# Reciprocals of an attention kernel moved to ScalarE as Ln and Exp, and the graph bias scaled once

## The diff under test

1. The reciprocals of k's and q's RMS norm (`Sqrt` on ScalarE, then reciprocal on VectorE) become `Ln` and then `Exp` with a scale of -0.5, both on ScalarE.
2. The reciprocal of the softmax denominator (VectorE) becomes `Ln` and then `Exp` with a scale of -1, both on ScalarE.
3. The graph scale is multiplied into rk where rk leaves PSUM (one instruction in place of the copy). The per-head scaled copies of rq and rk, made on VectorE before each head, are gone, and the bias products read rq and rk directly.

```diff
@@ k stage @@
                 def f_r1(e):
-                    e.activation(rowf[:, 0:512], ps[2][:, :], AF.Sqrt,
+                    e.activation(rowf[:, 0:512], ps[2][:, :], AF.Ln,
                                  bias=cstS[:, C_EPSRMS:C_EPSRMS + 1],
                                  scale=cstS[:, C_INV_D:C_INV_D + 1])
                 op("scalar", f_r1, (sPE, v_dmm))
                 ps2_free = (sAC, flush("scalar"))
                 def f_r3(e):
-                    e.reciprocal(rowf[:, 512:1024], rowf[:, 0:512])
-                op("vector", f_r3, ps2_free)
-                v_r3 = flush("vector")
+                    e.activation(rowf[:, 512:1024], rowf[:, 0:512], AF.Exp,
+                                 scale=cstS[:, C_NEGH:C_NEGH + 1])
+                op("scalar", f_r3)
+                v_r3 = flush("scalar")
...
@@ rk leaves PSUM @@
+                if kind == "rk":
+                    gcol = 3 if idx == 0 else idx
+                    def f_ev(e, bank=bank, dst_o=dst_o, gcol=gcol):
+                        e.tensor_scalar(ar[:, dst_o:dst_o + 512], bank[:, :],
+                                        gsS[:, gcol:gcol + 1], None, ALU.mult)
+                    op("vector", f_ev, (sPE, v_mm), (sDV, v_gs))
...
@@ q stage @@
                 def f_r1(e, sqslot=sqslot):
-                    e.activation(sqslot, ps[2][:, :], AF.Sqrt,
+                    e.activation(sqslot, ps[2][:, :], AF.Ln,
...
                 def f_r3(e, rs_o=rs_o, sqslot=sqslot):
-                    e.reciprocal(fst[:, rs_o:rs_o + 512], sqslot)
-                op("vector", f_r3, ps2_free, rs_free[hh % 3])
-                v_r3 = flush("vector")
-                sqr_free[hh % 2] = (sDV, v_r3)
+                    e.activation(fst[:, rs_o:rs_o + 512], sqslot, AF.Exp,
+                                 scale=cstS[:, C_NEGH:C_NEGH + 1])
+                op("scalar", f_r3, rs_free[hh % 3])
+                v_r3 = flush("scalar")
+                sqr_free[hh % 2] = (sAC, v_r3)
...
-                        op("vector", f_qraw, (sDV, v_r3))
+                        op("vector", f_qraw, (sAC, v_r3))
...
@@ start of a head of attention @@
-                v_rqs = 0
-                if h < HG:
-                    gcol = 3 if h < SYM else h // 4
-                    def f_rqs(e, h=h, jo=jo, gcol=gcol, sc=sc):
-                        e.tensor_scalar(ar[jo:jo + 32, AM_RQS:AM_RQS + 512],
...
-                        if h < SYM:
-                            e.tensor_scalar(ar[jo:jo + 32, AM_RKS:AM_RKS + 512],
...
-                    op("vector", f_rqs, rqs_free, (sDV, v_gs), qT_free[hh])
-                    v_rqs = flush("vector")
...
                     v_sc = pe(f_qk, sc_ps_free[par], qT_free[hh],
-                              (sDV, v_rqs) if h < HG else (sDV, 0),
                               inc=(h >= HG))
...
@@ end of a head of attention @@
                 def f_rd1(e):
-                    e.reciprocal(rowf[:, 512:1024], ps[2][:, :])
-                op("vector", f_rd1, (sPE, v_avden), rdn_free[0])
-                ps2_free = (sDV, flush("vector"))
+                    e.activation(xtb[:, 512:1024], ps[2][:, :], AF.Ln)
+                op("scalar", f_rd1, (sPE, v_avden))
+                ps2_free = (sAC, flush("scalar"))
+                def f_rd2(e):
+                    e.activation(rowf[:, 512:1024], xtb[:, 512:1024], AF.Exp,
+                                 scale=cstS[:, C_NEG1:C_NEG1 + 1])
+                op("scalar", f_rd2, rdn_free[0])
+                v_rd2 = flush("scalar")
                 def f_aT(e, h=h, avb=avb):
...
-                op("vector", f_aT, ps2_free)
+                op("vector", f_aT, (sAC, v_rd2))
```

More of the change, by code:

```diff
@@ L59, in build @@
     d_b1 = nc.dram_tensor("b1r", [128, 16], F32, kind="ExternalInput").ap()
-    d_cst = nc.dram_tensor("cst", [128, 8], F32, kind="ExternalInput").ap()
+    d_cst = nc.dram_tensor("cst", [128, 10], F32, kind="ExternalInput").ap()
     d_onesc = nc.dram_tensor("onesc", [128, 1], BF16, kind="ExternalInput").ap()
@@ L66, in build @@
     d_out = nc.dram_tensor("outT", [E, S], F32, kind="ExternalOutput").ap()
-    C_NEGC, C_EPSLN, C_EPSRMS, C_INV_E, C_INV_D, C_HALF, C_ZERO, C_ONE = range(8)
+    C_NEGC, C_EPSLN, C_EPSRMS, C_INV_E, C_INV_D, C_HALF, C_ZERO, C_ONE, \
+        C_NEGH, C_NEG1 = range(10)
     KT_O = 0
@@ L145, in build @@
     rbf = EC(nc.sbuf_tensor("rbf", [1, 512], BF16))
-    cstS = EC(nc.sbuf_tensor("cstS", [128, 8], F32))
+    cstS = EC(nc.sbuf_tensor("cstS", [128, 10], F32))
     qnwS = EC(nc.sbuf_tensor("qnwS", [128, 2], F32))
@@ L324, in f_kraw @@
                                     rowf[:, 512:1024], ALU.mult)
-                op("vector", f_kraw, (sDV, v_r3))
+                op("vector", f_kraw, (sAC, v_r3))
                 v_kraw = flush("vector")
@@ L353, in build, with f_ev @@
                 dst_o = (RSQ_O if kind == "rq" else RSK_O) + idx * S + tc * 512
-                def f_ev(e, bank=bank, dst_o=dst_o):
-                    e.tensor_copy(ar[:, dst_o:dst_o + 512], bank[:, :])
-                op("vector", f_ev, (sPE, v_mm))
+                if kind == "rk":
[4 more added lines that the diff above has]
+                    op("vector", f_ev, (sPE, v_mm), (sDV, v_gs))
+                else:
+                    def f_ev(e, bank=bank, dst_o=dst_o):
+                        e.tensor_copy(ar[:, dst_o:dst_o + 512], bank[:, :])
+                    op("vector", f_ev, (sPE, v_mm))
                 psum_free[par] = (sDV, flush("vector"))
@@ L402, in build @@
     y1st_free = [(sST, 0), (sST, 0)]
-    rqs_free = (sPE, 0)
     ps3_free = (sDV, 0)
@@ L553, in build @@
                 jo = 32 * (h % 4)
-                v_rqs = 0
-                if h < HG:
-                    gcol = 3 if h < SYM else h // 4
-                    def f_rqs(e, h=h, jo=jo, gcol=gcol, sc=sc):
-                        e.tensor_scalar(ar[jo:jo + 32, AM_RQS:AM_RQS + 512],
-                                        ar[jo:jo + 32, RSQ_O + (h // 4) * S + sc * 512:
-                                           RSQ_O + (h // 4) * S + sc * 512 + 512],
-                                        gsS[jo:jo + 32, gcol:gcol + 1], None, ALU.mult)
-                        if h < SYM:
-                            e.tensor_scalar(ar[jo:jo + 32, AM_RKS:AM_RKS + 512],
-                                            ar[jo:jo + 32, RSK_O + (h // 4) * S + sc * 512:
-                                               RSK_O + (h // 4) * S + sc * 512 + 512],
-                                            gsS[jo:jo + 32, gcol:gcol + 1], None, ALU.mult)
-                    op("vector", f_rqs, rqs_free, (sDV, v_gs), qT_free[hh])
-                    v_rqs = flush("vector")
                 av_q = []
@@ L584, in build, with f_b1m @@
                         issym = h < SYM
-                        def f_b1m(e, bank=bank, h=h, jo=jo, tt=tt, issym=issym):
+                        def f_b1m(e, bank=bank, h=h, jo=jo, tt=tt, issym=issym,
+                                  sc=sc):
                             return e.matmul(bank[:, :],
@@ L588, in f_b1m @@
                                                RSK_O + (h // 4) * S + (tt + 1) * 128],
-                                            ar[jo:jo + 32, AM_RQS:AM_RQS + 512],
+                                            ar[jo:jo + 32, RSQ_O + (h // 4) * S + sc * 512:
+                                               RSQ_O + (h // 4) * S + sc * 512 + 512],
                                             start=False, stop=(not issym),
@@ L593, in build, with f_b2m @@
                         if issym:
-                            def f_b2m(e, bank=bank, h=h, jo=jo, tt=tt):
+                            def f_b2m(e, bank=bank, h=h, jo=jo, tt=tt, sc=sc):
                                 return e.matmul(bank[:, :],
@@ L597, in f_b2m @@
                                                    RSQ_O + (h // 4) * S + (tt + 1) * 128],
-                                                ar[jo:jo + 32, AM_RKS:AM_RKS + 512],
+                                                ar[jo:jo + 32, RSK_O + (h // 4) * S + sc * 512:
+                                                   RSK_O + (h // 4) * S + sc * 512 + 512],
                                                 start=False, stop=True,
@@ L654, in build @@
                 rdn_free[0] = (sDV, v_aTf)
-                rqs_free = (sPE, sPE.n)
                 emit_spills([1, 2, 3, 3][sc] if S == 2048 else 8)
@@ L859, in _host_inputs @@
     base["b1r"] = np.ascontiguousarray(np.asarray(L0_ffn_bias1, f32).reshape(16, 128).T)
-    cst = np.zeros((128, 8), f32)
+    cst = np.zeros((128, 10), f32)
     cst[:, 0] = -NEGC
@@ L868, in _host_inputs @@
     cst[:, 7] = 1.0
+    cst[:, 8] = -0.5
+    cst[:, 9] = -1.0
     base["cst"] = cst
```

## What the kernel has to compute

```python
xn = _layernorm(x)                                    # x: (8, 2048, 2048) f32
# attention: 16 heads of 128, 4 kv heads, 12 heads with a graph bias of rank 32
q = _rms_norm(xn @ Wq.T, q_norm_w); k = _rms_norm(xn @ Wk.T, k_norm_w); v = xn @ Wv.T
q, k = _rope(q, k)
Rq, Rk = xn @ Wrq.T, xn @ Wrk.T                       # (B, 12, S, 32)
bias = einsum('bhsr,bhtr->bhst', Rq, Rk)
bias[:, :4] = (bias[:, :4] + bias[:, :4].transpose(0, 1, 3, 2)) * 0.5
bias = bias * graph_scale[None, :, None, None]        # heads 12 to 15: no bias
attn = softmax(where(causal, q @ k.T / sqrt(128) + bias, min))
y1 = (attn @ v) @ Wo.T
# ffn on the same xn, hidden size 8192
y2 = gelu(xn @ W0.T + b0) @ W1.T + b1
return x + y1 + y2
# _rms_norm(x, w) = x * rsqrt(mean(x * x) + 1e-6) * w
```

## Where the time went without the edit

| what | value |
|---|---|
| time, median of 2 runs (lowest, highest) | 5905.74 us (5871.55, 5939.93) |
| the profiled execution, its time / span of its slowest core | 5870.4 us / 5868.7 us |
| PE busy | 3930.6 us (67%) |
| PEld busy (weight loads, overlap PE) | 1366.2 us (23%) |
| DVE (VectorE) busy | 1208.1 us (21%) |
| ACT (ScalarE) busy | 830.3 us (14%) |
| POOL (GpSimd) busy | 458.2 us (8%) |

### Its profile

One profiled execution on the slowest core, in us unless ns is written; L12 is line 12 of the kernel. 1 busy time (PEld: TensorE's weight loads), 2 busy tenths in 40 slices (PEclk: granted clock), 3 DMA queues, 4 the chain that ended last, 5 costly groups with the idle time before them and its releaser, 6 DMA issues.

```text
span 5868.7 us, 42558 instructions; the slowest of 8 cores (5830.4 to 5868.7 us)
## 1 busy us (share of the span) xinstructions
PE 3930.6 (67%) x14112; PEld 1366.2 (23%) x14112; DVE 1208.1 (21%) x1373; ACT 830.3 (14%) x1201; POOL 458.2 (8%) x548
## 2 busy tenths in 40 slices
PE   1357644445555656445657556799899889988988
PEld 1112111112111211111211111233333333333333
DVE  5542133422223232232131231100000000000000
ACT  1100011110111211212112213311001001100100
POOL 0000002120111201102101101100000000000000
PEclk9868565567566775666765666999999999999999
DMA  2201323243232413313512312244544554454454
GB/s 89 72 22 58 108 72 122 72 156 116 82 108 75 164 48 111 136 68 134 176 45 77 129 61 93 72 137 148 165 150 140 162 161 139 148 167 149 139 162 150
DMA packets 176455, 672.17 MB, mean 115 GB/s; under 512 B 22002, under 2 KB 30322, under 8 KB 152178
## 3 DMA queue, kind: packets, MB, share of 16 engines
q1 hardware_dynamic: 108146, 400.98, 21.9%
q10 hardware_dynamic: 36864, 159.40, 8.2%
q0 software_dynamic: 31232, 109.07, 4.7%
HBM read 560.32 MB, written 109.05 MB: 114 GB/s over the span
## 4 chain that ended last, share of the span: by engine, by line
PE 45%; DMA 30%; DVE 13%; issue 5%; ACT 3%; POOLq 3%; DVEq 1%; ACTq 0%; SPq 0%; POOL 0%
DMA wcbb<-wbf 16%; PE ps L723 12%; PE ps L750 7%; PE ps L480 6%; DMA wcbf<-w 5%; DVE fst L506 4%; PE ps L575 4%; PE ps L586 4%; DMA wbf<-wcbb 3%; PE ps L623 3%; PE ps L294 3%; DMA wcbf<-wv 3%; POOLq L130 3%; PE ps L630 3%; DVE rowf L645 2%
## 5 line engine op out<-in xcount | busy, mean ns | idle before, releaser
L750 PE MATMUL ps<-ar,wcbb 128*128 128x512 bf16 x4096 | 923.9, 381 | 142.6 <-DMA wcbb<-wbf 134.5
L723 PE MATMUL ps<-xnT,wcbb 128*128 128x512 bf16 x4096 | 913.6, 379 | 69.5 <-DMA wcbb<-wbf 59.0
L575 PE MATMUL ps<-ar 128*128 128x512 bf16 x640 | 348.6, 549 | 552.4 <-DVEq L130 489.4
L604 ACT ACTIVATE ar<-ps,cstS 128x512 bf16<-128x512 f32 x640 | 439.7, 687 | 1274.3 <-PE ps L586 661.5
L750 PEld LDWEIGHTS ps<-ar,wcbb 128*128 128x128 bf16 x4096 | 386.9, 98 | 679.6 <-issue 256.8
L723 PEld LDWEIGHTS ps<-xnT,wcbb 128*128 128x128 bf16 x4096 | 386.4, 98 | 596.7 <-issue 171.5
L767 DVE SCALAR_TENSOR_TENSOR fst<-ps,b1S,ar 128x512 f32<-128x512 f32 x64 | 48.1, 751 | 2009.0 <-PE ps L750 1750.5
L645 DVE RECIPROCAL rowf<-ps 128x512 f32<-128x512 f32 x64 | 214.9, 3358 | 1167.8 <-PE ps L630 1167.8
L480 PE MATMUL ps<-xnT,wcbb 128*128 128x512 bf16 x1024 | 359.0, 527 | 143.5 <-DMA wcbb<-wbf 75.7
L623 PE MATMUL ps<-ar 128*128 128x512 bf16 x640 | 333.6, 521 | 146.7 <-POOLq L130 146.4
L613 POOL TENSOR_TENSOR ar<-ar,maskS 128x512 bf16<-128x512 bf16 x256 | 294.0, 1149 | 1423.8 <-ACTq L130 1368.4
(11 more groups left out here) (71 smaller groups left out, 1779.7 us busy)
## 6 DMA issues: line engine op xcount, KB each, us to landing
wcbb<-wbf SPq DMA_DIRECT2D x608, 512.0 KB
wcbf<-w ACTq DMA_DIRECT2D x128, 1024.0 KB, 5.2
wbf<-wcbb POOLq DMA_DIRECT2D x160, 512.0 KB, 3.6
wcbf<-x SPq DMA_DIRECT2D x16, 1024.0 KB
wcbf<-wv SPq DMA_DIRECT2D x64, 256.0 KB
wcbf<-wq SPq DMA_DIRECT2D x16, 1024.0 KB
wcbf<-wo SPq DMA_DIRECT2D x16, 1024.0 KB
xtb<-xT ACTq DMA_DIRECT2D x64, 256.0 KB, 3.9
```

Of the source, the lines that this page charges most:

```text
L575: return e.matmul(bank[:, :], ar[:, KT_O + g * S + tt * 128: KT_O + g * S + (tt + 1) * 128], ar[:, QT_O + hh * 512:QT_O + hh * 512 + 512], ...
L604: e.activation(ar[:, PB_O + slot * 512:PB_O + (slot + 1) * 512], bank[:, :], AF.Exp, bias=cstS[:, C_NEGC:C_NEGC + 1])
L723: return e.matmul(bank[:, :], wcbb[:, slot * 2048 + ec * 128: slot * 2048 + (ec + 1) * 128], xnT[:, ec * S + sc * 512: ec * S + sc * 512 + ...
L750: return e.matmul(bank[:, :], wcbb[:, slot * 2048 + i * 128: slot * 2048 + (i + 1) * 128], ar[:, HACT_O + ncb * 512:HACT_O + (ncb + 1) * 512],
```

## Forecast, written ahead of the run

The prediction took TensorE in the attention stages to be bounded by waits for VectorE's in-order queue. Gains of 320 + 42 + 120, about 480 us, gave 5425 us, 8 times in 10 between 5270 and 5640.

## Timing with the edit

New time over old: 0.9035, so faster.

| | before | after |
|---|---|---|
| time, median | 5912.08 us (10 runs) | 5330.4 us (11 runs) |
| ratio of times, 95% interval | | 0.9035 [0.9005, 0.9065] |
| profiled execution: span of its slowest core | 5868.7 us | 5331.1 us |
| DVE busy | 1208.1 us | 704.7 us |
| ACT busy | 830.3 us | 954.5 us |

The change is faster by 9.65%.

What follows compares the result with a forecast made beforehand.

Steps and rivals of the forecast that it cites:

- The likeliest case: Whole kernel: 5425 us predicted, 8 times in 10 between 5270 and 5640; faster by over 2% given 0.95.
- TensorE's rotation of q: q stage: rotation no longer stands behind the new head's reciprocal on VectorE; 64 x 5 = 320 us gained.
- The rotation of k: k stage: rotation still waits, but 2.6 us less in 16 places; 42 us gained.
- The heads of attention: First QK of a head: freed from VectorE's spill casts, still held by ScalarE's loads; 120 us gained, none in first chunk.
- strongest way to a slower kernel: Table loads exposed at 144 places (370 us), spill loads delayed 4 us in 43 heads (170 us): 5965 us; slower 0.01.
- The open term: k and attention parts: alternating Ln and Exp tables lose 2.6 us in 80 places, about 200 us: 5630 us; chance 0.4.

## Review

### Why the prediction was right, and which terms were off

The direction and the range held: 5425 us with 5270 to 5640 was forecast, 5330.4 measured. The likeliest case was 95 us too slow, and that is what larger errors of both signs left over. 37 us of it are not the change's: the forecast counted down from 5905.74 us, the median of two executions, while its waits were read from one with a span of 5868.7 us.

- **Main cause.** TensorE's rotation of q no longer waits in VectorE's in-order queue behind the next head's 3.35 us reciprocal. The wait fell from 329.0 to 20.7 us, and the q projection's matmuls from 359 to 272 us busy. With q's reciprocal alone put back in its old place the kernel took 5763.3 us in one execution, 433 more. The prediction said 320 us for the wait; 308 were measured.
- **Why it was order first.** In the kernel before, with the rotation of the head before queued ahead of the reciprocal and nothing else changed, the time went to 0.9554 of what it was [0.9489, 0.9619], and the q projection's matmuls to 290 us busy. In the changed kernel, with q's reciprocal back on VectorE, that order gives 288 of the 433 us. The rest needs the reciprocal to leave VectorE's queue, which in the shorter q heads had become the next limit.
- **The rotation of k**, which waits for k's reciprocal, was said to win 42 us and won 86.5 - 44.3 = 42.
- **The term that was left out.** The prediction priced the q stage by its wait alone and took the matmuls as they were. With the gap closed, the clock granted to TensorE there rose from 0.71 to 1.00 in the stretches read, 16 matmuls took 3.62 us instead of 6.17, and 359 - 272 = 87 us came on top; all other matmuls together were busy another 42 us less. That outweighs the 56 us by which the heads, below, brought less than was said, and is the largest piece of the miss.
- **The heads of attention** were said to win 120 us, none of it in the first chunk of 512 queries. They won 64: 150 us at the first QK of a head, of which 86 went on to AV, the product of the exponentials with v, which waits for GpSimd's masks behind the stores of the feed-forward weights. The mechanism was right: the QK leaves VectorE's casts of the feed-forward weights and meets ScalarE's exponentials behind the loads of these weights, with 11.31 us of the wait left, in the head that was read, where 11.5 was said. Two sizes were off. In the first chunk the masks' wait grew by 77.5 us (51.7 to 129.2) against 58.6 won at the first QK (74.8 to 16.2), so 19 us were lost there where neither gain nor loss was said. In the other three chunks the first QK won 91 us (476.1 to 384.6) and the masks lost 9, so 83 us came of the 120.
- **A part that costs time.** The prediction named the later start of the loads, behind Ln and Exp, as something that limits the gain, and priced it, 4 us in 43 heads or 170 us, only in its strongest way to a slower kernel. It did not say that the denominator's part of the change loses by it. With that part alone undone the kernel took 5120.0 us, 210 less than with the whole change; with Ln and Exp kept, but the loads, casts and stores of the feed-forward weights issued ahead of them, 5122.6 us in one execution. In the head that was read the loads start 5.0 us after the last exponential instead of 0.2, and 3.36 us of that are Ln's wait for the last denominator product. The price was about right: with that part undone the first QK waits 169 us less in the last three chunks (384.6 to 215.6), 3.9 us for each of the 16 + 16 + 11 = 43 heads that bring weights there, and 13 us less in the first.
- **The scaled copies of rq and rk.** With them put back the kernel took 5593.3 and 5630.5 us, some 260 to 300 more. Without this part the later loads would have reached the first QK through the casts, with 658 us of waits instead of 489.
- **The open term, table loads between Ln and Exp,** was given a chance of 0.4 and didn't come: three table loads are left in the whole program, where the kernel before had 17 (8 + 7 + 1 + 1). The Trainium skill, "ScalarE: Activation LUTs", section "Table sets: the hidden batching unit", says that one set holds both functions; the trace agrees, with no load in 144 pairs of Ln and Exp. Of the strongest way to a slower kernel the 370 us of table loads fell with them; the other half, the later loads of the feed-forward weights, is the part that costs time.

### What to carry to other kernels

Ask of each wait on an in-order queue which instruction in front holds it, and whether that instruction is needed there at all: a call moved up won 4.5% with nothing removed. Before work goes to another engine, look at what stands behind it on that engine's queue, DMA issues above all: here ScalarE stood idle for 3.36 us before Ln, and Ln and Exp still cost 210 us, since the loads queued behind them, and the next head behind the loads, had to wait as well. And where a gap of TensorE closes, price the matmuls beside it at the other clock level too.

### What the runs showed of the hardware that had not been expected

TensorE's clock did not follow how busy it was. The kernel after in stretches (us, PE, PEld, DVE, ACT and POOL busy with counts, granted clock, DMA share, GB/s), first the q stage of the third chunk, then its first head of attention:

```profile
1842.00:1867.00 25.00, 20.57 (x92) 8.77 (x90) 11.17 (x20) 10.51 (x16) 0.00 (x0) 1.00 0.25 84
1873.00:1884.00 11.00, 11.00 (x24) 1.84 (x23) 0.00 (x0) 3.44 (x5) 0.00 (x0) 0.50 0.00 0
```

With gaps, 20.57 of 25 us busy, the q stage was granted 1.00, the 2.4 GHz level. The attention tiles that followed kept TensorE busy without a gap and were granted 0.50, the 1.2 GHz level. The Trainium skill, "TensorE: Matmul & The Clock Gate", section "Part 1: The HAM clock gate (the "warmup" mystery)", gives the busy engine the full clock; this stretch shows otherwise.

Why was not tried, but the heads differ. The first four of the 16 have two bias products of 32 rows in each key tile, beside three products of 128 rows; the next eight have one, the last four none. One head of each kind in the fourth chunk, from one denominator's Ln to the next:

```profile
2726.10:2774.80 48.70, 37.87 (x81) 6.55 (x80) 4.37 (x4) 12.32 (x19) 6.25 (x7) 0.50 0.27 97
2814.00:2851.20 37.20, 22.61 (x65) 5.29 (x64) 4.37 (x4) 12.29 (x18) 6.25 (x7) 0.68 0.37 128
3143.50:3163.10 19.60, 14.46 (x49) 4.24 (x48) 0.69 (x1) 12.29 (x18) 4.60 (x4) 0.85 0.00 0
```

They were busy for 0.78, 0.61 and 0.74 of their time and were granted 0.50, 0.68 and 0.85: the busiest got the lowest clock. In this chunk the clock falls with the number of 32-row products; in the second chunk, where the heads are shorter, it hardly does (0.50 to 0.65, whatever the head). Whether these products are the cause stays open.
